# Loads of the next batch spread over four steps in the projection stage of a graph-attention kernel

**Trace summary.** How to read it: one execution, slowest core, us unless ns; L and a number is a source line. 1 busy time by engine, 2 the same in 40 slices (tenths; PEclk the granted TensorE clock), 3 DMA queues, 4 the chain that set the end, 5 groups by cost and what they waited for, 6 DMA issues and landing times.

```text
span 3738.8 us, 89233 instructions
## 1 busy us (share of the span) xinstructions
PE 3671.8 (98%) x34336; PEld 2557.7 (68%) x34336; DVE 2603.3 (70%) x5124; ACT 2153.6 (58%) x3615; POOL 1829.0 (49%) x1526
## 2 busy tenths in 40 slices
PE   7999999999999999999999999999999999999998
PEld 5788888788875666666666666666666666666665
DVE  5554454544438777887787877878778787787875
ACT  3222222222227777777777777777777777777774
POOL 2252432424304555555555555555555555555554
PEclk9999999999999999999999999999999999999999
DMA  7766666656555555555555555555555555565553
GB/s 287 259 229 226 253 241 237 230 217 253 197 186 142 156 152 163 151 162 156 152 163 151 159 159 151 162 153 160 156 152 163 152 159 157 152 162 153 159 156 91
DMA packets 308722, 665.44 MB, mean 178 GB/s; under 512 B 33280, under 2 KB 66048, under 8 KB 306432
## 3 DMA queue, kind: packets, MB, share of 16 engines
q1 hardware_dynamic: 308352, 660.33, 58.6%
HBM read 458.76 MB, written 201.45 MB: 177 GB/s over the span
## 4 chain that ended last, share of the span: by engine, by line
PE 69%; DVE 0%; DMA 0%; SPq 0%; POOL 0%; issue 0%; POOLq 0%; DVEq 0%
PE y_ps L909 25%; PE s_ps L879 20%; PE t_ps L893 15%; PE y_ps L921 9%; PE s_ps L921 0%; DMA k_hl<-qk_scratch 0%; DVE pT L826 0%; DVE probs L815 0%; DVE xy L839 0%; DVE oT_lo L833 0%; DMA xy<-in_x 0%; SPq L676 0%; POOL xy L736 0%; POOL xy L731 0%; SPq L78 0%
## 5 line engine op out<-in xcount | busy, mean ns | idle before, releaser
L726 POOL TENSOR_SCALAR probs<-probs,recip 128x1024 f32<-128x1024 f32 x1024 | 1148.0, 1121 | 1240.8 <-DVE recip L821 1240.8
L815 DVE CUSTOM_DVE_ANT_0 probs<-s_ps,mask 128x1024 f32<-128x1024 f32 x1024 | 1246.6, 1217 | 59.8 <-PE s_ps L879 59.4
L760 ACT ACTIVATE probs<-probs,low 128x1024 f32<-128x1024 f32 x1024 | 1183.2, 1156 | 2.5 <-DVE low L815 2.5
L826 DVE COPY pT<-t_ps 128x512 f32<-128x512 f32 x1024 | 698.0, 682 | 467.6 <-PE t_ps L893 467.5
L909 PE MATMUL y_ps<-pT,v_sb 128*64 128x512 f32 x4096 | 964.8, 602 | 0.8 <-DVE pT L826 0.8
L893 PEld LDWEIGHTS t_ps<-ident,probs 64*128 64x128 f32 x16384 | 647.0, 138 | 402.2 <-issue 321.3
L766 ACT COPY pT<-t_ps 128x512 f32<-128x512 f32 x1024 | 600.6, 586 | 540.3 <-PE t_ps L893 530.2
L893 PE MATMUL t_ps<-ident,probs 64*128 64x64 f32 x16384 | 698.2, 224 | 10.8 <-DVE pT L826 10.7
L879 PE MATMUL s_ps<-k_hl,q_hh 64*128 64x512 f32 x4096 | 687.4, 411 | 6.3 <-PEq L98 4.2
L306 POOL TENSOR_TENSOR xT<-xT,row_bc 128x512 f32<-128x512 f32 x240 | 363.6, 1551 | 645.7 <-DMA row_bc<-stat_scratch 571.9
L909 PEld LDWEIGHTS y_ps<-pT,v_sb 128*64 128x64 f32 x4096 | 260.9, 136 | 394.4 <-issue 368.7
(11 more groups left out here) (73 smaller groups left out, 4074.5 us busy)
## 6 DMA issues: line engine op xcount, KB each, us to landing
k_hl<-qk_scratch SPq DMA_DIRECT2D x512, 256.0 KB, 4.3
qk_scratch<-hi_out SPq DMA_DIRECT2D x128, 512.0 KB, 3.2
qk_scratch<-lo_out SPq DMA_DIRECT2D x128, 512.0 KB, 4.0
q_hh<-qk_scratch SPq DMA_DIRECT2D x256, 256.0 KB, 4.0
q_ll<-qk_scratch SPq DMA_DIRECT2D x256, 256.0 KB, 4.3
v_sb<-v_scratch SPq DMA_DIRECT2D x128, 512.0 KB, 5.2
v_scratch<-v_out SPq DMA_DIRECT2D x64, 512.0 KB, 2.9
xy<-in_x SPq DMA_DIRECT2D x128, 256.0 KB, 2.6
```

Of the source, the lines that this page charges most:

```text
L726: nc.gpsimd.tensor_scalar(probs[:, j, :], probs[:, j, :], recip[:, j:j + 1], 1.0, ALU.mult, ALU.mult).then_inc(normed, 1)
L760: nc.scalar.activation(probs[:, j, :], probs[:, j, :], ACT.Exp, bias=low[:, j:j + 1], scale=-1.0, accum_out=total[:, j:j + 1]).then_inc(ex ...
L815: nc.vector.tensor_tensor_reduce(probs[:, j, :], s_ps[k % 2][:, :], mask[:, qt, :], 1.0, 3.0e38, ALU.add, ALU.min, low[:, j:j + 1]).then_i ...
L826: nc.vector.tensor_copy(pT[:, slot, hd, :, 2 * qt * HD:(2 * qt + 1) * HD], t_ps[0][:, :].rearrange("p (t n) -> p t n", t=T)).then_inc(kept ...
```

**Old kernel.**

| what | value |
|---|---|
| median of 3 runs | 3744.42 us (3739.09 to 3754.94) |
| profiled execution | 3740.84 us, span 3738.8 us |
| PE (TensorE) busy | 3671.8 us, 98% |
| DVE (VectorE) busy | 2603.3 us, 70% |
| ACT (ScalarE) busy | 2153.6 us, 58% |
| POOL (GpSimd) busy | 1829.0 us, 49% |
| DMA, mean over the span | 178 GB/s |

**Reference program.**

```python
# x (16, 1024, 512) f32, adj (1024, 1024) of 0/1; 8 heads of 64
h = relu(layernorm(x))                        # eps 1e-5, no scale or shift
q, k, v = (h @ W + b for W, b in ((Wq, bq), (Wk, bk), (Wv, bv)))
scores = q k^T / 8 + (1 - adj) * -1e9         # per batch and head
x = x + softmax(scores) v @ Wo + bo
```

**Change tried.** In the steps of batches 1 to 14 (b >= 1 with a batch left), the four loads of the turned batch stood ahead of all stores of the batch, with the load of the rows' table behind them. Now each quarter is loaded at the head of one of the steps j = 0 to 3, in front of that step's two stores, and the table at j = 1, behind the second quarter. Each store waits for its half to be taken out first, so a load behind it in the program goes out later. Nothing else differs, and step 0 is as it was.

```diff
                     for n in range(QK_PARTS):
                         load_qk(sp, sh, qk_d, early, 0, 0, n)
-                if left and not masks_beside(b):
-                    for c in range(C):
-                        load_turned(b, c)
-                    load_rows(b)
                 for j in range(J):
                     if masks_beside(b):
...
                     else:
+                        if left and j < C:
+                            load_turned(b, j)
+                        if left and j == 1:
+                            load_rows(b)
                         if left >= 3 and j >= J - X_QUARTERS:
```

**Effect.** About level: a run takes 0.4% more time than it did.

| | before | after |
|---|---|---|
| median | 3745.6 us (8 runs, 3739.09 to 3754.94) | 3761.77 us (8 runs, 3756.06 to 3765.96) |
| span of the profiled execution | 3738.8 us | 3763.7 us |
| ratio | | 1.004, 95% interval 1.0029 to 1.005 |

The kernel became 16.2 us slower (3761.77 - 3745.6). It is a small loss, but clear of the scatter. The spans of the two profiled executions lie further apart, 24.9 us (3763.7 - 3738.8), because that of before is among its fastest runs and that of after among its slowest.

The account below looks back on a forecast made before the run. The prediction took TensorE to bound the projection stage, where the change acts. It summed 3744.4 us, minus 1 for the removed queueing, plus 4 for the layer norm beside GpSimd, to 3747 us, range 3736 to 3760.

Parts of the forecast that it names:

- what bounds the stage: Projection stage, batches 1 to 14: TensorE is the bound, busy 777.29 of 786 us in twelve batches.
- the old queueing: Loads ahead of the first two stores: ScalarE waited three times, 14.3 us, none reaching TensorE; removing it gains 0 to 2 us.
- 9 us of idle time: TensorE's idle time in twelve batches of the projection stage, all that better transfers could give back there.
- GpSimd's own slack: GpSimd's sixteen passes run about 529 to 554, not 518.5 to 543.1; V part keeps some 8 us slack, no new wait.
- the layer norm beside GpSimd: VectorE's layer norm wholly beside GpSimd: last operation up to 1.3 us more, ahead of TensorE's low half; about 4 us in all.
- some already covered: Some of twelve layer norms already ran beside GpSimd's passes, so 0.3 us was taken for each.
- The prediction's worst case: Every layer norm meets the worst alignment with GpSimd's passes, costing TensorE 2 us more: 24 us, giving 3768 us.

**Why the prediction was wrong.**

The forecast was 3747 us, about 3 us more than before and at most 3760 us; the kernel took 3761.77 us, 16.2 us more.

**The main cause.** The new place of the loads costs nothing measurable by itself. It lets the last quarter of the turned batch land later, GpSimd starts its sixteen passes later, and they then cover VectorE's layer norm of another batch from end to end. The chain of that layer norm grew from 8.05 to 9.10 us in the mean of thirteen batches, and the low halves that TensorE waits for stand behind it. In the two traces TensorE's waits for them grew by 12.1 us, and its clock, which fell behind more of these waits, cost 6.8 us more. The runs show the cause: with all loads in their old place and only GpSimd's start put about where the change puts it (4.5 us ahead of the layer norm), the kernel took 3764.85 us, 14.8 us above the kernel before in its rounds, against 16.2 us for the change; with GpSimd held until the layer norm had ended, the changed kernel took 3725.1 us and the one before 3725.63 us, each some 21 us below the kernel before (3746.91 us).

**The mechanism of one chain.** Beside GpSimd, the five operations behind the reciprocal, all on tiles of 128x8, take 1.0 to 1.5 us each in place of 0.17 us, and the one ahead of it 0.2 to 2.9 us, by where in a pass it comes: each ends when a pass of GpSimd, 1.5 us long, ends. The reciprocal takes 0.20 us in both cases. The Trainium skill, "SBUF — State Buffer", section "Who interferes with whom", calls the port pair that VectorE and GpSimd share an exclusive lock, so that an operation which needs it waits for the whole of the other's instruction, and counts a tensor_tensor with both inputs in SBUF among those; by that rule, the trace agrees, with 1.46 us beside GpSimd and 0.17 us without it for the product that gives the rows' scale. Before the change, one of the five got off with 0.17 us in each of the thirteen chains: in eight the second product, in the short gap between two groups of GpSimd's passes, and in five the last operation, as GpSimd had ended. One of the eight:

```profile
604.20 0.17 DVE L425 TENSOR_TENSOR t<-t,ve 128x8 f32<-128x8 f32 x1
...
604.32 6.08 POOL L306 TENSOR_TENSOR xT<-xT,row_bc 128x512 f32<-128x512 f32 x4 [0.18 <-POOL xT L306]
```

These rows are of the kernel before. After the change GpSimd ran on behind the last operation, and the gap came earlier (in the batch that begins its layer norm at 546.39 us, on the reciprocal at 547.84), which has no use for it: none of the five got off in any of the thirteen chains.

**Right: what bounds the stage, and that the old queueing was off the path.** The prediction said that TensorE bounds the stage and that taking the loads from in front of the stores gives back 0 to 2 us. With GpSimd apart from the layer norm the two orders of loads took 3725.1 us (loads spread) and 3725.63 us (loads bundled), though with the bundled loads ScalarE waited for stores nine times, 44.6 us in all. Its figure of 9 us of idle time, as the most that better transfers could give back, is no bound for the stage: from the first layer norm to the thirteenth, holding GpSimd took 17.9 us off the kernel before (801.2 to 783.3 us), of which 11.3 us had been idle time of TensorE and 3.4 us its low clock; the other 3 us show as neither.

**Right: GpSimd's own slack.** The prediction expected GpSimd's passes about 10.5 us later in the batch, and no new wait of the V tiles, which need them. Against the layer norm they came 11.5 us later (16.2 - 4.7), and the waits of ScalarE for V tiles are 226.9 us between 150 and 1100 us in each of the two traces.

**Wrong in size: the layer norm beside GpSimd.** The prediction had a term for this. It said that the last operation of the chain, cheap in the batch it had read (0.17 us), would cost up to 1.3 us more and delay TensorE; but it gave the term 0.3 us for each of twelve layer norms, "some already covered", 4 us in all. That is the step that failed: TensorE's waits for the low half grew by 12.1 us over twelve batches (22.6 - 10.5), 1.0 us each, more than three times as much. The chain grew by 1.05 us in the mean of thirteen (9.10 - 8.05). The prediction took most chains for already covered; but every chain of the kernel before had one operation that got off cheaply, so its loss came every time. The prediction's worst case, 2 us for each of twelve layer norms or 24 us in all, was for the waits about twice too dear.

**Missing: the clock behind the wait.** The prediction had no term for it, though one of its twelve stretches showed a granted clock of 0.97. Of the twelve intervals between layer norms, two took 69.1 and 70.0 us before; after the change six took 69.2 to 69.8 us, and the others 66.8 to 67.7 us. In the long ones the clock fell behind TensorE's wait (waits of 1.86 and 2.86 us before, of 1.95 to 2.63 us after); behind other waits of up to 2.12 us it did not, and what decides it is left open. The changed kernel, right behind its wait of 1.95 us:

```profile
556.00:558.00 2.00, 1.25 (x4) 1.08 (x5) 1.88 (x2) 0.03 (x1) 2.00 (x2) 0.84 0.52 195
558.00:560.00 2.00, 2.00 (x6) 1.51 (x6) 0.00 (x0) 0.00 (x0) 1.97 (x2) 0.50 1.07 334
560.00:562.00 2.00, 2.00 (x9) 1.57 (x8) 0.00 (x0) 0.00 (x0) 1.85 (x2) 0.81 0.91 214
```

A granted clock of 0.50 is 1.2 GHz in place of 2.4, the lower of TensorE's two levels, and costs some 1.6 to 1.7 us each time (69.3 against 67.7 us with GpSimd's start held). The Trainium skill, "TensorE: Matmul & The Clock Gate", section "What's actually happening", knows these two levels and none between; by that rule the trace agrees, with 0.50 and 1.00 where a stretch lies wholly on one side. Four more such falls make about 6.8 us.

**The sum of the two traces.** From the first layer norm to the thirteenth before took 801.2 us and after 820.1 us, 18.9 us more: 12.1 us of waits (23.4 against 11.3 us) and 6.8 us of clock. Another 1.2 us lies ahead of the first of them and 3.0 us between the thirteenth and the first load of the attention stage (issued at 1107.6 against 1130.7 us), which holds the thirteenth wait, 1.8 us against 0.5, and one more fall of the clock. The last 1.8 us arise behind that load; they aren't explained. In medians the loss is 16.2 us, as most other runs of the kernel before were slower than its profiled one. That they had more long chains or more falls of the clock is likely but not shown.

**What to carry to other kernels.**

A load that lands later moves the engine that waits for it, so ask which work of another engine it then overlaps, and read the duration of that work's operations with and without the overlap. Where small dependent VectorE operations stand ahead of something the bounding engine waits for, keep GpSimd's long passes off them: one wait that held GpSimd until the layer norm had ended gave 0.6% against the kernel before, in either order of the loads, more than the order of the loads itself was worth. And a wait of the bounding TensorE may cost more than its own length: count the matmuls behind it at the low clock.

**What was not expected of the hardware.**

- A difference of 1.9 us in GpSimd's start (6.4 or 4.5 us ahead of the layer norm) made 8.5 us in the kernel's loss: 6.3 us in the one case (3753.24 against 3746.91 us) and 14.8 us in the other (3764.85 against 3750.02 us, timed in other rounds). The chains were 8.9 and 9.3 us and the waits of TensorE 1.7 and about 2.1 us; the clock stayed at 1.00 behind the former in every batch and fell behind some of the latter.
- With GpSimd's start tied to a semaphore of the step, the chain repeats to within 0.1 us over thirteen batches, and the time of a whole execution to 3.2 us or less with the hold behind the layer norm (3723.28 to 3726.43 us), where the kernel before scattered over 16 us and more (3739.09 to 3754.94 us in eight runs). Left to the landing of a DMA, the chain varied from 7.05 to 10.0 us.
- Reciprocal took 0.20 us beside GpSimd and without it, when the operations behind it, of the same shape, took up to 1.5 us.
